# Attention kernel: the two heads' products of a step ordered S T T S, the PV product in column halves

**Profile.** The page is one execution under the profiler, slowest core; times in us unless marked ns, Lnnn a source line. Parts: engine busy times, 40 slices in busy tenths (PEclk is TensorE's granted clock), DMA queues, the critical chain, the costliest instruction groups (busy, mean ns, idle before and its releaser), DMA issues.

```text
span 906.1 us, 13986 instructions
## 1 busy us (share of the span) xinstructions
PE 704.3 (78%) x4622; PEld 207.1 (23%) x4622; DVE 690.2 (76%) x1100; ACT 569.5 (63%) x690; POOL 389.6 (43%) x676
## 2 busy tenths in 40 slices
PE   3568787888788887878888788878888788778772
PEld 1212122222222222222222222222222222212121
DVE  3577888888888788878888888888888888888600
ACT  0026676676767676766667667676667676666760
POOL 3245245463625445372635546362544537211222
PEclk8559999999999999999999999999999999999996
DMA  5432434252534435243444525153443424331101
GB/s 179 128 94 71 129 94 140 74 153 57 128 118 120 141 86 152 76 119 104 109 141 105 157 69 155 56 130 114 120 141 86 152 68 111 113 92 48 51 32 42
DMA packets 78934, 96.48 MB, mean 106 GB/s; under 512 B 15632, under 2 KB 50192, under 8 KB 78864
## 3 DMA queue, kind: packets, MB, share of 16 engines
q1 hardware_dynamic: 78864, 95.59, 37.6%
HBM read 47.58 MB, written 39.32 MB: 96 GB/s over the span
## 4 chain that ended last, share of the span: by engine, by line
PE 65%; DVE 21%; issue 8%; DMA 2%; SPq 2%; ACT 1%; POOL 1%; POOLq 0%; DVEq 0%; ACTq 0%
PE o_ps L433 26%; DVE neg_max L610 19%; PE r_ps L420 17%; PE t_ps L408 10%; PE r_ps L464 4%; PE r_ps L465 3%; PE r_ps L442 3%; PE r_ps L447 1%; DMA den<-o_scr 1%; SPq L291 1%; ACT probs L531 1%; DMA qk_slot<-qk_scr 0%; SPq L318 0%; DMA qk_scr<-parts 0%; DVE den_rcp L626 0%
## 5 line engine op out<-in xcount | busy, mean ns | idle before, releaser
L610 DVE TENSOR_REDUCE neg_max<-r_ps 128x1 f32<-128x512 f32 x1024 | 656.4, 685 | 159.7 <-PE r_ps L420 140.0
L531 ACT ACTIVATE probs<-t_ps 128x1024 f32<-128x1024 f32 x512 | 510.7, 1023 | 184.4 <-PE t_ps L408 184.1
L420 PE MATMUL r_ps<-qk_slot 48*128 48x512 bf16 x1024 | 203.0, 389 | 173.5 <-DVE neg_max L610 155.0
L433 PE MATMUL o_ps<-probs,v_slot 128*32 128x512 f32 x2048 | 273.6, 606 | 0.8 <-ACT probs L531 0.7
L408 PE MATMUL t_ps<-qk_slot 51*128 51x512 bf16 x1024 | 199.2, 386 | 1.3 <-ACT probs L531 1.2
L690 POOL CAST max_parts<-neg_max 128x16 bf16<-128x16 f32 x64 | 12.6, 196 | 251.5 <-DVE neg_max L610 251.2
L420 PEld LDWEIGHTS r_ps<-qk_slot 48*128 48x128 bf16 x1024 | 56.8, 94 | 266.8 <-DVE neg_max L610 242.6
L408 PEld LDWEIGHTS t_ps<-qk_slot 51*128 51x128 bf16 x1024 | 49.4, 93 | 268.3 <-ACT probs L531 147.8
L670 POOL TENSOR_TENSOR rope_b<-qk_swap,cos_sin 128x512 f32<-128x512 f32 x30 | 38.0, 1268 | 61.0 <-DMA qk_swap<-qk_raw 61.0
L433 PEld LDWEIGHTS o_ps<-probs,v_slot 128*32 128x32 f32 x2048 | 40.3, 108 | 65.9 <-issue 64.3
L464 PE MATMUL r_ps<-w_att,att_n 128*128 128x256 f32 x128 | 42.5, 414 | 14.1 <-POOL att_n L736 14.1
(11 more groups left out here) (67 smaller groups left out, 357.1 us busy)
## 6 DMA issues: line engine op xcount, KB each, us to landing
qk_slot<-qk_scr SPq DMA_DIRECT2D x256, 128.0 KB, 3.3
qk_scr<-parts SPq DMA_DIRECT2D x32, 384.0 KB, 3.1
qk_scr<-parts SPq DMA_DIRECT2D x32, 256.0 KB, 3.2
o_scr<-o_sum SPq DMA_DIRECT2D x32, 256.0 KB, 2.0
qk_swap<-qk_raw SPq DMA_DIRECT2D x30, 256.0 KB, 3.5
x_all<-x_t SPq DMA_DIRECT2D x16, 256.0 KB, 3.7
qk_scr<-parts SPq DMA_DIRECT2D x32, 128.0 KB, 3.1
att<-o_scr SPq DMA_DIRECT2D x16, 256.0 KB
```

Source lines behind the costliest of these rows:

```text
L420: mm = pe.matmul(r_ps[:, banks[h], :], qk_slot[rows, m % SLOTS, 0, u, P * c:P * c + P], qk_slot[rows, m % SLOTS, 1, u, :], start=True, sto ...
L433: mm = pe.matmul(o_ps[32 * j:32 * j + 32, :], v_slot[:, m % V_SLOTS, c, j, :], probs[:, c, j // 2, j % 2, :], start=(c == 0 and m % 2 == 0 ...
L531: act.activation(probs[:, c, u, :, :], t_ps[:, step % 2, :, :], ACT.Exp, scale=SCALE).then_inc(p_ready, 1)
L610: dve.tensor_reduce(neg_max[:, m % 3, h, u, c:c + 1], r_ps[:, next(score_banks), :], AX.X, ALU.max, negate=True).then_inc(s_read, 1)
```

**Old kernel.**

- median of three runs: 908.63 us (907.1 to 909.17)
- profiled execution: 907.98 us, span 906.1 us
- PE (TensorE) busy: 704.3 us, 78%
- DVE (VectorE) busy: 690.2 us, 76%
- ACT (ScalarE) busy: 569.5 us, 63%
- POOL (GpSimd) busy: 389.6 us, 43%
- chain that ended last: PE 65%, DVE 21%, issue 8%
- scores, L420: 1024 products, mean 389 ns; 155.0 us idle before them on DVE
- shifted scores, L408: 1024 products, mean 386 ns
- weighted values, L433: 2048 products, mean 606 ns
- row maxima, L610: 1024, mean 685 ns; 140.0 us idle before them on PE L420
- exponentials, L531: 512, mean 1023 ns; 184.1 us idle before them on PE L408

**Reference program.**

```python
# x: (16, 512, 128) f32; 16 heads of 8; layernorm has no affine part, eps 1e-5
xq, xk, xv = x @ wq.T, x @ wk.T, x @ wv.T        # split into heads
xq, xk = rope(xq), rope(xk)
probs = softmax(xq @ xk.T / sqrt(8))             # per batch and head, 512 x 512
att = (probs @ xv) @ wo.T
x = layernorm(x + att)
x = layernorm(x + x @ sign(weight).T)
```

**Modification.** In a step TensorE now issues score h=0, shifted score h=1, shifted score h=0, score h=1 and then half of a chunk's weighted values: 256 of the 512 columns, the other half in the next step. Each score product takes its ring bank and signals by itself, and each maximum waits for its own. Projections, transposed maxima and output layers come ahead of the scores in a step, in TensorE's order, the ring's and ScalarE's. The exponential still covers both heads. Tail work of a batch comes two steps later; the accumulator's copy also, with the next chunk that writes it one step behind it.

```diff
+PV_LAG = 4
 def out_at(at, half):
-    return batch_at(at, 6 + half, 4)
+    return batch_at(at, 6 + half, 6)
 def ring_uses():
...
-        if score_step(at) is not None:
-            here += ["score", "score"]
         if query_at(at) is not None or key_at(at) is not None:
...
+        if score_step(at) is not None:
+            here += ["score", "score"]
...
-            def score_pair(step):
+            def scores(step, h):
...
-                banks = [ring_bank("score") for h in range(2)]
-                for h in range(2):
-                    rows = slice(HALF * h, HALF * h + TERM_ROWS)
-                    mm = pe.matmul(r_ps[:, banks[h], :], ...)
-                mm.then_inc(s_full, 1)
+                rows = slice(HALF * h, HALF * h + TERM_ROWS)
+                pe.matmul(r_ps[:, ring_bank("score"), :], ...).then_inc(s_full, 1)
-            def weighted_values(m, c):
+            def weighted_values(m, c, half):
...
+                cols = slice(SEQ // 2 * half, SEQ // 2 * half + SEQ // 2)
                 for j in range(GH):
-                    mm = pe.matmul(o_ps[32 * j:32 * j + 32, :], v_slot[:, m % V_SLOTS, c, j, :],
-                                   probs[:, c, j // 2, j % 2, :], ...)
-                mm.then_inc(pv_done, 1)
+                    mm = pe.matmul(o_ps[32 * j:32 * j + 32, cols], v_slot[:, m % V_SLOTS, c, j, :],
+                                   probs[:, c, j // 2, j % 2, cols], ...)
+                if half == 1:
+                    mm.then_inc(pv_done, 1)
...
-                if (step := shifted_step(at)) is not None:
-                    shifted_scores(step)
-                if (step := score_step(at)) is not None:
-                    score_pair(step)
-                if k % 2 == 1:
-                    chunk = m * TILES + (k - 3) // 2
-                        weighted_values(*divmod(chunk, TILES))
...
+                ahead, now = score_step(at), shifted_step(at)
+                if ahead is not None:
+                    scores(ahead, 0)
+                if now is not None:
+                    shifted_scores(now, 1)
+                    shifted_scores(now, 0)
+                if ahead is not None:
+                    scores(ahead, 1)
+                chunk, half = divmod(at - PV_LAG, 2)
+                if 0 <= chunk < STAGES * TILES:
+                    weighted_values(*divmod(chunk, TILES), half)
...
             def exp(step):
-                act.wait_ge(t_full, step + 1)
+                act.wait_ge(t_full, 2 * step + 2)
...
-                dve.wait_ge(s_full, step + 1)
                 for h in range(2):
+                    dve.wait_ge(s_full, 2 * step + h + 1)
                     dve.tensor_reduce(neg_max[:, m % 3, h, u, c:c + 1], r_ps[:, next(score_banks), :],
                                       AX.X, ALU.max, negate=True).then_inc(s_read, 1)
```

More of the change, by code:

```diff
@@ L287, in gather @@
                 if m >= SLOTS:
-                    sp.wait_ge(t_full, (m - SLOTS + 1) * STEPS)
+                    sp.wait_ge(t_full, (m - SLOTS + 1) * 2 * STEPS)
                 for side in range(2):
@@ L332, in _ @@
                     gather(m)
-                if (m := stage_at(at, 1, 3)) is not None and m % 2 == 1:
+                if (m := stage_at(at, 1, 5)) is not None and m % 2 == 1:
                     j, b = m // 2, m // GROUPS
@@ L341, in _ @@
                         .then_inc(o_out_done[j % 2], 16)
-                if (b := batch_at(at, 4, 6)) is not None:
+                if (b := batch_at(at, 5, 0)) is not None:
                     for n in range(2):
@@ L352, in _ @@
                         .then_inc(att_in_done, 16)
-                if (b := batch_at(at, 5, 3)) is not None:
+                if (b := batch_at(at, 5, 5)) is not None:
                     sp.wait_ge(rcp_ready, b + 1)
@@ L359, in _ @@
                         .then_inc(rcp_out_done, 16)
-                if (b := batch_at(at, 5, 5)) is not None:
+                if (b := batch_at(at, 5, 7)) is not None:
                     sp.wait_ge(rcp_out_done, (b + 1) * 16)
@@ L368, in _ @@
                     if b >= 2:
-                        sp.wait_ge(s_full, (b - 1) * GROUPS * STEPS)
+                        sp.wait_ge(s_full, (b - 1) * GROUPS * 2 * STEPS)
                     spread(b)
-                if (b := batch_at(at, 8, 6)) is not None:
+                if (b := batch_at(at, 9, 0)) is not None:
                     sp.wait_ge(norm, (b + 1) * NORM_STEPS)
@@ L397, in ring_bank, with shifted_scores @@
                 return n % RING
-            def shifted_scores(step):
+            def shifted_scores(step, h):
                 m, k = stage_of(step)
@@ L405, in shifted_scores @@
                     pe.wait_ge(p_ready, step - 1)
-                for h in range(2):
[L407 to L410, removed]
-            def score_pair(step):
+                rows = slice(HALF * h, HALF * h + QK_ROWS)
+                pe.matmul(t_ps[:, step % 2, h, :], qk_slot[rows, m % SLOTS, 1, u, P * c:P * c + P],
+                          qk_slot[rows, m % SLOTS, 0, u, :], start=True, stop=True).then_inc(t_full, 1)
+            def scores(step, h):
                 m, k = stage_of(step)
@@ L416, in score_pair @@
                     pe.wait_ge(gather_done[m % SLOTS], (m // SLOTS + 1) * 64)
-                banks = [ring_bank("score") for h in range(2)]
-                for h in range(2):
-                    rows = slice(HALF * h, HALF * h + TERM_ROWS)
-                    mm = pe.matmul(r_ps[:, banks[h], :], qk_slot[rows, m % SLOTS, 0, u, P * c:P * c + P],
-                                   qk_slot[rows, m % SLOTS, 1, u, :], start=True, stop=True)
-                mm.then_inc(s_full, 1)
-            def weighted_values(m, c):
[L425 to L431, removed]
-                for j in range(GH):
-                    mm = pe.matmul(o_ps[32 * j:32 * j + 32, :], v_slot[:, m % V_SLOTS, c, j, :],
-                                   probs[:, c, j // 2, j % 2, :],
-                                   start=(c == 0 and m % 2 == 0), stop=(c == TILES - 1 and m % 2 == 1))
-                mm.then_inc(pv_done, 1)
+                rows = slice(HALF * h, HALF * h + TERM_ROWS)
@@ new lines, in scores @@
+                pe.matmul(r_ps[:, ring_bank("score"), :], qk_slot[rows, m % SLOTS, 0, u, P * c:P * c + P],
+                          qk_slot[rows, m % SLOTS, 1, u, :], start=True, stop=True).then_inc(s_full, 1)
+            def weighted_values(m, c, half):
+                if half == 0:
+                    if c == 0:
+                        pe.wait_ge(v_staged, m + 1)
+                        if m == 0:
+                            pe.wait_ge(w_read, 3)
+                        if m % 2 == 0 and m:
+                            pe.wait_ge(o_read, m // 2)
+                    pe.wait_ge(p_ready, (m * TILES + c + 1) * PAIRS)
+                cols = slice(SEQ // 2 * half, SEQ // 2 * half + SEQ // 2)
+                for j in range(GH):
+                    mm = pe.matmul(o_ps[32 * j:32 * j + 32, cols], v_slot[:, m % V_SLOTS, c, j, :],
+                                   probs[:, c, j // 2, j % 2, cols],
+                                   start=(c == 0 and m % 2 == 0 and half == 0),
+                                   stop=(c == TILES - 1 and m % 2 == 1 and half == 1))
+                if half == 1:
+                    mm.then_inc(pv_done, 1)
@@ L482, in _ @@
             for at in range(FIRST, LAST):
-                m, k = stage_of(at)
-                if (step := shifted_step(at)) is not None:
-                    if step == 0:
-                        pe.wait_ge(first_rope, 2 * 2 * FIRST_STEPS)
-                    shifted_scores(step)
-                if (step := score_step(at)) is not None:
-                    score_pair(step)
-                if k % 2 == 1:
-                    chunk = m * TILES + (k - 3) // 2
-                    if 0 <= chunk < STAGES * TILES:
-                        weighted_values(*divmod(chunk, TILES))
                 if (b := query_at(at)) is not None:
@@ L506, in _ @@
                         layer_out(b, half)
+                ahead, now = score_step(at), shifted_step(at)
+                if ahead is not None:
+                    scores(ahead, 0)
+                if now is not None:
+                    if now == 0:
+                        pe.wait_ge(first_rope, 2 * 2 * FIRST_STEPS)
+                    shifted_scores(now, 1)
[5 more added lines that the diff above has]
+                    weighted_values(*divmod(chunk, TILES), half)
                 if at == -13:
@@ L527, in exp @@
                 c, u = divmod(k, PAIRS)
-                act.wait_ge(t_full, step + 1)
-                if u == 0 and m:
+                act.wait_ge(t_full, 2 * step + 2)
+                if k % PAIRS == 0 and m:
                     act.wait_ge(pv_done, (m - 1) * TILES + c + 1)
@@ L536, in _ @@
             for at in range(FIRST, LAST):
[L537 to L544, removed]
```

(18 more changed lines are left out.)

**Estimate beforehand.** VectorE was to set the pace: 690 us busy, 73 us before and after its maxima, 75 us starved by extras in 16 batches and 3 us for the later tail sum to 841 us, range 798 to 892 us.

**Outcome.** Run time went down by 9.1%.

The kernel took 826.19 us (median of four runs; 824.88 to 826.92) against 908.51 us before (four runs), a ratio of 0.909 (95% interval 0.908 to 0.911): 82 us less.

A forecast was written before the change was run, and what follows sets the result against it.

The forecast's parts named there:

- the loop that the prediction described: Before the change, TensorE and VectorE take turns: 2.8 us per turn of two steps, VectorE idle about 1.1 us behind weighted values.
- One maximum frees the pair's second bank: Before the change, the score pair waits for its second bank, which VectorE frees only after one maximum, 0.7 us.
- VectorE sets the pace at 1.29 us a step, TensorE needs about 1.0: In each step after the change, two maxima take VectorE 1.29 us; TensorE needs about 1.0 us, ScalarE about as much.
- Half a block costs 0.55 us: Between score products after the change stands at most half a block of weighted values, about 0.55 us.
- The way to a slower kernel: On TensorE, half blocks cost 0.85 us and heads' score products lose overlap (0.39 + 0.39): 1.63 us per step; slower: chance 0.12.
- the 940 us: Kernel time forecast if TensorE needs 1.63 us per step plus 0.22 us of extras.
- the forecast's 73 us: Over the whole kernel, some 73 us lie before VectorE's maxima begin or after they end.
- VectorE is busy 690 us: Over the whole kernel, VectorE's busy time was taken as 690 us.
- Extras starve VectorE by 4.5 to 5 us a batch, 1.1 us an output half; 73 us of lead and tail, 3 us later: Per batch: output halves 1.1 us each, projections 1.2, accumulator copy and handoffs one more; 75 us in 16; later tail 3 us.

**Why the prediction was right.**

The time, 826.19 us, lies in the forecast range of 798 to 892 us, and the direction was right. The main cause of the measured outcome is the loop that the prediction described: TensorE waited for VectorE to free a bank for a whole pair, the two score products of a step (155.0 us of idle before score products), then ran a block of weighted values of 1.07 us behind which VectorE ran dry (140.0 us of idle before maxima). The change opened it from both sides. In the kernel before, handing over banks singly took 29 us off, cutting the blocks into halves 36 us, both together 71 us of the 82. The order score, two shifted scores, score is worth 17 us: with both shifted scores ahead of both scores in the kernel after, it took 843.43 us. The other moves (the extras, that is projections, transposed maxima and output layers, ahead of the scores; weighted values and tail work later) cost 5 us, by 843.43 us against 838.18 us for the two parts in the old kernel. The new order pays only with the single handoff: with banks freed in pairs again, all else as after the change, the kernel took 986.04 us.

Point by point:

- "One maximum frees the pair's second bank": right where only scores used the ring of three banks. Where the transposed maxima held the third bank, the pair waited for both maxima (an idle of 0.99 us instead of 0.66 us before the score product). Behind an output half no such wait shows, since both maxima were done by then. The single handoff lets the first product go after the first of the two maxima there too; what that is of the 29 us was not measured.
- "VectorE sets the pace at 1.29 us a step, TensorE needs about 1.0": right between extras, but closely. TensorE's step measured 1.11 us (0.57 weighted values, 0.32 and 0.22 for the scores), and VectorE's four maxima of two steps took 2.48 us. Over a batch it does not hold. An estimate from the timeline after gives TensorE 32 steps of 1.11 us, two output halves of 1.93, query and key projection of 1.06 each, value projection of 1.09 and four transposed maxima of 0.17: 43 us of the 46.5 us that a batch takes. VectorE was busy 648.6 / 16 = 40.5 us. TensorE has more work of its own, and the chain that ended last is 67% TensorE.
- "Half a block costs 0.55 us": 0.57 us in the chain. The way to a slower kernel, 0.85 us and lost overlap of the heads, did not come: the products of the two heads still start together. No row had given the 0.85 us, and the 940 us left out the lead and tail: 512 steps of 1.63 + 0.22 us are 947 us, with the forecast's 73 us 1020 us.
- "VectorE is busy 690 us": mis-sized by 29 us. It was busy 660.7 us. Maxima whose scores are there start about 0.60 us apart (twelve in 7.25 us), while each record alone lasts 0.68 us. The single handoff is what lets the first maximum of a pair start so close to the one before. With it alone VectorE was busy 677.7 us, with half blocks alone 687.1 us, with both 660.7 us, and with the pair handoff put back in the kernel after 690.4 us.
- "Extras starve VectorE by 4.5 to 5 us a batch, 1.1 us an output half; 73 us of lead and tail, 3 us later": together 151 us of idle, measured 824.9 - 660.7 = 164.2 us. Lead and tail (before the first maximum and after the last) were smaller, 80.4 - 12.2 = 68.2 us. Between them VectorE was idle for 744.5 - 648.6 = 95.9 us, 6.0 us in each of the 16 batches, against 75 us forecast. The output halves are most of the miss: they starve VectorE by 1.50 and 1.74 us in turn, 3.2 us a batch instead of 2.2.

The two errors pull against each other: 841 - 29 + 13 = 825 us, the span. That the forecast came within 2% is in part luck. What the sum had left out entirely, that gapless maxima are cheaper, was larger than its error on the extras.

A batch shows where the 82 us came from. It took 826.5 / 16 = 51.7 us in the phase of the maxima and now takes 46.5 us, 5.1 us less. VectorE's busy time fell by 29.5 / 16 = 1.8 us a batch, its idle time by the other 3.3.

**What to carry to other kernels.**

Where two engines pass banks of a small ring, hand them over one by one, and ask what the ring holds when an odd use stands in it: with three banks and pairs, one extra use turns a wait for one result into a wait for two. A long block on the producer costs little while it is shorter than the work the consumer has queued (nine maxima across whole blocks took 5.72 us, with no gap of 0.15 us), but it adds to whatever long work comes next to it; look next at the longest thing that still stands between two products, here the output halves. Compare the engines over a whole period, extras and all, and not over a plain step: here VectorE has more work in a plain step, and TensorE, by the estimate above, in a batch. Putting the product that the consumer needs first in a step helps only if it is also taken and signalled by itself.

**What the runs showed of the hardware.**

Row maxima of 128 x 512 float32 out of PSUM last 681 ns each in the records but follow each other every 0.60 us if their data are there (twelve in 7.25 us); a score product that waits for a maximum starts 0.15 us after its end in the kernel before (median of 210 waits), and again with pairs put back in the kernel after (450 waits), but 0.06 us after it with the single handoff alone in the kernel before (243 waits); why they differ is open. A maximum starts 0.04 us after the modelled end of the product that it waits for (medians of both kernels), at most 0.11 us. Halving the columns of a float32 product with eight small weight loads cost little: 0.57 us in the chain for 256 columns against 1.00 us for 512, so 0.14 us more for the same work. Over 256 chunks that is some 36 us of TensorE's time (an estimate from these two figures), which the shorter waits outweigh: with whole blocks put back the kernel took 23 us longer.
